# An LSTM over gathered neighbours: the tail rows of every second step copied one by one by SyncE

**Trace summary.** One profiled execution on the slowest core, in us unless ns is written; L12 is line 12 of the kernel. 1 busy time (PEld: TensorE's weight loads), 2 busy tenths in 40 slices (PEclk: granted clock), 3 DMA queues, 4 the chain that ended last, 5 costly groups with the idle time before them and its releaser, 6 DMA issues.

```text
span 2054.3 us, 34463 instructions
## 1 busy us (share of the span) xinstructions
PE 1904.2 (93%) x11178; PEld 1540.9 (75%) x11178; DVE 1369.8 (67%) x2292; ACT 1456.1 (71%) x2547; POOL 1517.1 (74%) x1598
## 2 busy tenths in 40 slices
PE   8899999999999999999879999999999999999998
PEld 3478777777777777777667778777778777777777
DVE  8777666666666666666556666666666666666665
ACT  4667777777777777777667777777777777777764
POOL 4677777777777777777777777777777777777773
PEclk9999999999999999999989999999999999999999
DMA  7566767767766766667677776767777776676775
GB/s 262 195 207 211 211 210 211 210 211 211 210 211 210 212 209 211 211 210 212 203 213 205 208 203 201 210 204 207 204 202 209 203 204 206 204 207 204 200 211 169
DMA packets 165546, 426.88 MB, mean 208 GB/s; under 512 B 47497, under 2 KB 60126, under 8 KB 165514
## 3 DMA queue, kind: packets, MB, share of 16 engines
q0 software_dynamic: 136064, 405.08, 66.5%
q1 hardware_dynamic: 29300, 21.14, 3.3%
q10 hardware_dynamic: 150, 0.27, 0.0%
HBM read 410.28 MB, written 16.00 MB: 208 GB/s over the span
## 4 chain that ended last, share of the span: by engine, by line
POOL 58%; issue 20%; PE 12%; DMA 5%; DVE 4%; POOLq 1%; ACT 1%; SPq 0%; DVEq 0%; ACTq 0%
POOL rows L376 55%; PE ps L500 5%; DMA rows<-gate_table,step_idx 4%; POOL tail_rows L363 2%; PE ps L515 2%; PE ps L514 2%; PE ps L513 2%; DVE rows L731 1%; PE ps L568 1%; POOLq L373 0%; DVE h_lo L848 0%; DVE x_sb L787 0%; DVE moments L692 0%; DVE stats L685 0%; ACT cell L625 0%
## 5 line engine op out<-in xcount | busy, mean ns | idle before, releaser
L376 POOL DMA_INDIRECT rows<-gate_table,step_idx x1512 | 1432.4, 947 | 464.3 <-issue 448.7
L500 PEld LDWEIGHTS ps<-ident,rows 128*128 128x128 f32 x6024 | 689.9, 142 | 278.0 <-issue 151.7
L500 PE MATMUL ps<-ident,rows 128*128 128x128 f32 x6024 | 805.8, 277 | 98.9 <-DMA rows<-gate_table,step_idx 89.2
L617 ACT ACTIVATE ps<-ps,bias_cols 128x512 f32<-128x512 f32 (+1 forms) x1235 | 776.7, 634 | 122.5 <-PE ps L515 107.2
L513 PE MATMUL ps<-h_hi,w_hh_hi 128*128 128x512 f32 x1488 | 649.8, 437 | 0.0
L515 PE MATMUL ps<-h_hi,w_hh_lo 128*128 128x512 f32 x1488 | 589.6, 396 | 0.0
L514 PE MATMUL ps<-h_lo,w_hh_hi 128*128 128x512 f32 x1488 | 588.1, 395 | 0.0
L653 ACT ACTIVATE tanh_c<-cell 128x512 f32<-128x512 f32 x416 | 252.1, 606 | 392.6 <-DVE cell L829 384.4
L843 DVE TENSOR_TENSOR ps<-ps,tanh_c 128x512 f32<-128x512 f32 x372 | 260.3, 700 | 281.9 <-ACT tanh_c L653 281.9
L823 DVE TENSOR_TENSOR ps<-ps,cell 128x106 f32<-128x106 f32 (+1 forms) x403 | 268.5, 666 | 208.8 <-ACT ps L617 208.7
L515 PEld LDWEIGHTS ps<-h_hi,w_hh_lo 128*128 128x128 f32 x1488 | 280.4, 188 | 65.1
(11 more groups left out here) (56 smaller groups left out, 358.2 us busy)
## 6 DMA issues: line engine op xcount, KB each, us to landing
rows<-gate_table,step_idx POOLq DMA_INDIRECT x1512, 3.6
gate_table<-rows SPq DMA_DIRECT2D x48, 256.0 KB, 2.0
out<-x_sb SPq DMA_DIRECT2D x12, 256.0 KB
x_sb<-x SPq DMA_DIRECT2D x3, 768.0 KB, 8.5
step_idx<-steps SPq DMA_DIRECT2D x64, 24.5 KB
x_sb<-x SPq DMA_DIRECT2D x1, 512.0 KB, 5.6
tail_rows<-gate_table,step_idx POOLq DMA_INDIRECT x32
cell<-x,step_idx POOLq DMA_INDIRECT x24, 3.4
```

The costliest lines, as they stand in the source:

```text
L376: pool.indirect_dma_start(rows[:, slot, j, :], None, table, bass.IndirectOffsetOnAxis(ap=step_idx[:, s, g * TPG + j:g * TPG + j + 1].bitca ...
L500: last = nc.tensor.matmul(ps[:, base + q, j * P:j * P + m], src[:, q * hid:(q + 1) * hid], ident[0:m, 0:m], start=(j == 0), stop=first_ste ...
L617: return nc.scalar.activation(ps[:, 4 * (k % 2) + q, 0:width(b.group(k))], ps[:, 4 * (k % 2) + q, 0:width(b.group(k))], ACT.Sigmoid, bias= ...
```

**Old kernel.**

| | before |
|---|---|
| time, median of 3 | 2056.0 us |
| profiled execution: its time, its span | 2056.6 us, 2054.3 us |
| TensorE matmul busy | 1904.2 us (93%) |
| GpSimd busy | 1517.1 us (74%) |
| ScalarE busy | 1456.1 us (71%) |
| VectorE busy | 1369.8 us (67%) |
| chain that ended last, by engine | POOL 58%, issue 20%, PE 12%, DMA 5% |
| granted TensorE clock, mean | 0.989 |

**Reference program.**

```python
h = jnp.maximum(_layernorm(x, axis=-1), 0.0)          # x: (6250, 128)
x = x + _L0_gnn_ref(h, edge_index, w_ih, w_hh, b_ih, b_hh, w_lin, b_lin)
...
# _L0_gnn_ref, deg = 200000 // 6250 = 32
seq = x[col].reshape(n, deg, d)
def step(carry, x_t):
    h, c = carry
    gates = x_t @ w_ih.T + h @ w_hh.T + b
    i, f, g, o = jnp.split(gates, 4, axis=-1)
    c = jax.nn.sigmoid(f) * c + jax.nn.sigmoid(i) * jnp.tanh(g)
    h = jax.nn.sigmoid(o) * jnp.tanh(c)
    return ((h, c), None)
h_last = ...                                          # state after 32 steps
return h_last @ w_lin.T + b_lin
```

**Patch.** In the odd steps of the second batch GpSimd no longer gathers the tail rows. SyncE loads the 106 indices of such a step into one partition, reads them into registers eight at a time, and issues one transfer of one row (2 KB) for each; the first 53 rows behind the index load of the even step, the other 53 behind that of the odd step. TensorE waits for all 106 of them. The tail rows of even steps stay with GpSimd.

```diff
+LOADED = 8
...
+            def odd_tail(b, i, part):
+
+                if part == 0:
+                    sp.dma_start(tail_idx[:, :], tail_steps[bass.ds(2 * i + 1, 1), :]).then_inc(tail_idx_loaded, 16)
+                    sp.wait_ge(tail_idx_loaded, 16 * (i + 1))
+                    wait_from_one(sp, tail_used, 2 * i)
+                    sp.sem_inc(odd_tails_cleared, 1)
+                r0, r1 = part * tail // 2, (part + 1) * tail // 2
+                for c0 in range(r0, r1, LOADED):
+                    c1 = min(c0 + LOADED, r1)
+                    _, at = nc.values_load_multi_w_load_instructions(
+                        tail_idx[:, c0:c1], engines=[mybir.EngineType.SP],
+                        min_val=0, max_val=n_nodes - 1,
+                        skip_runtime_bounds_check_because="the row's address is checked by the DMA itself")
+                    for r, node in zip(range(c0, c1), at):
+                        sp.dma_start(tail_rows[r:r + 1, 1, :], table[bass.ds(node, 1), :]
+                                     ).then_inc(tail_landed[1], 16)
+
             def load_steps(b, i):
...
                     sp.dma_start(step_idx[:, s, :], steps[bass.ds(t, 1), :, :].rearrange("a p n -> p (a n)")
                                  ).then_inc(idx_loaded[s], 16)
-
+                    if b.tail_group in b.groups:
+                        odd_tail(b, i, s)
+
+            for k in range(4):
+                sp.wait_ge(table_stored[k], 16 * len(range(k, n_tiles, 4)))
             passes(sp, load_steps)
...
                         pool.sem_inc(gathers_cleared, 1)
+                    if b.is_tail(k) and s == 1:
+                        continue
                     if b.is_tail(k):
...
                     if is_tail:
-                        pe.wait_ge(tail_landed[s], 16 * (i + 1))
+                        pe.wait_ge(tail_landed[s], 16 * (1 if s == 0 else tail) * (i + 1))
...
+        "tail_steps": np.ascontiguousarray(steps[:, :, -1]),
```

More of the change, by code:

```diff
@@ L81, in splits, with lstm_gnn @@
         return self.split0 + 2 * self.full_width * i + self._full(k)
-def lstm_gnn(nc, x, steps, w_ih_t, w_hh_t, b_ih, b_hh, w_lin_t, b_lin, out):
+def lstm_gnn(nc, x, steps, tail_steps, w_ih_t, w_hh_t, b_ih, b_hh, w_lin_t, b_lin, out):
     n_nodes, dim = x.shape
@@ L147, in lstm_gnn @@
         tail_rows = sb("tail_rows", [P, 2, gates])
+        tail_idx = sb("tail_idx", [1, P], I32)
         cell = sb("cell", [P, GROUPS + 2, W])
@@ L194, in lstm_gnn @@
         tail_used = sem("tail_used")
+        tail_idx_loaded = sem("tail_idx_loaded")
+        odd_tails_cleared = sem("odd_tails_cleared")
         gathers_cleared = sem("gathers_cleared")
```

**Estimate beforehand.** GpSimd was taken to bound the second batch: removing 16 x 1.87 = 29.9 us, less a little for TensorE's waits, gains about 26 us, thus 2030 us, with 8 chances in 10 for 2022 to 2140 us.

**After the run.** The kernel after takes 2137.9 us (median of four runs, 2137.27 to 2138.88) against 2055.6 us (2054.63 to 2057.07) for the kernel before in the same runs: a ratio of 1.04, 95% interval 1.0384 to 1.0416. It is slower by 82 us. The profiled execution took 2138.9 us, its span is 2137.0 us.

What follows compares the result with a forecast made beforehand.

Steps and rivals of the forecast that it cites:

- What was taken away: Second batch, GpSimd's queue: removing 16 odd-step tail gathers of 1.87 us saves 29.9 us, all on the path.
- the 4 us that were set aside for TensorE's waits: Second batch: a little of the 29.9 us is lost to TensorE's own waits, leaving a gain of about 26 us.
- What was added: Idle SyncE takes 106 one-row copies and 14 index reads per two steps; they hide if below 0.58 us a copy.
- a bound of 0.58 us for each copied row: SyncE's room per copy, index reads and address arithmetic included: a 61.9 us pass of two steps over 106 copies.
- The rival: SyncE at 0.7 us a copy delays step indices for GpSimd: pass 74 us, kernel about 2220 us; slower had 0.34.
- the gain: Whole kernel: faster by over 0.2%, about 26 us expected, with a chance of 0.6.
- the transfers themselves would not disturb: Second batch: the small extra traffic finds the engines for transfers about 70% used.

**Why the prediction was wrong.**

**What was taken away was right.** The forecast was that GpSimd sets the pace of the second batch, that 16 tail gathers of 1.87 us would leave its queue, and that nearly all of the 29.9 us would show in the time. With the 106 copies of a pass replaced by one transfer of fixed rows the kernel took 2026.6 us, 29.0 us less than before. At most 0.9 us of it was lost: of the 4 us that were set aside for TensorE's waits, nearly all were not needed.

**What was added was mis-sized; this is the step that failed.** The forecast compared SyncE with a bound of 0.58 us for each copied row, its share of index reads and arithmetic included, said that it had no row to price it by, and took the copies to stay below. They cost 69.4 / 106 = 0.65 us, as one pass of the trace shows. SyncE then needs 69.4 us for a pass in which GpSimd would need 61.9 us, and it becomes the limit: in 900 us of the batch it waits 11.8 us in all. That is the main cause of the slower kernel. Between the run with one transfer and the kernel after, a pass grows from 61.9 to 69.4 us in twelve of the thirteen passes of the loop, and from 63.4 to 81.4 us in the first, together by 109 us; the kernels are 111 us apart. The trace before does hold a part of the price, SyncE's issue of a step's indices:

```profile
L308 SPq DMA_DIRECT2D step_idx<-steps x63: 327/333/457, 67.4 to 1970.3; - x63
```

Taken for the issue of one copy, 0.33 us would have left 0.25 us of the bound for all the rest. The copies' issue then took 0.23 us. No row of that trace has a read of indices.

**What made up the excess was not foreseen.** The copies alone are within the bound: 0.41 us each, 43.5 us a pass. The reads of the indices into registers add 18.4 us (the gap at the turn of the loop, the wait for the indices and the rest 7.5 us), and seven of the 14 are slow: they start at elements 53, 61 and so on, and take 1.93 us for eight indices, where a read from a multiple of eight takes 0.79 us. With nothing changed but the split, at row 56 so that every read starts at a multiple of eight, the median read took 0.783 us and the kernel 2046.4 us, 91.5 us less than after the change. So the slow reads are the larger part of the excess, but not all of it: without them a pass still takes 63.6 us, 0.60 us for each row. A slow read of five indices took 1.34 us, so three more indices cost 0.59 us, 0.2 us each; an aligned read of five took 0.79 us like one of eight. The Trainium skill, "Runtime: NRT & Kernel Launch", section "Instruction fetch mechanics", puts the runtime's own loads of registers at about 200 ns for each register; the slow reads, here of indices in SBUF, agree with that at 0.2 us for each further index, the aligned ones do not, at 0.1 us for each of eight.

**The rival was the right one, and its price too high.** The slower outcome was described as SyncE falling behind and the step indices coming late for GpSimd, at 0.7 us a copy and 2220 us. This is what happened, at 0.65 us and 2137.9 us. It was given 0.34 of the chances, less than the gain. With the copies sent to a slot that nobody reads, and all tails gathered by GpSimd again, the kernel still took 2138.5 us: late step indices alone are enough, and TensorE's wait of about 9 us a pass for tail rows, in the kernel after, adds nothing that shows: without that wait the time is the same within 1 us.

**That the transfers themselves would not disturb was right.** With all 106 copies of a pass kept, but only two reads and the same eight rows copied again and again, the kernel took 2027.4 us, within 1 us of the run with one transfer.

With the split at row 56 the kernel gains only 9 us of the 29, because a pass of SyncE still takes 63.6 us where GpSimd needs 61.9 us; what of the remaining work could be taken out was not tried.

**What to carry to other kernels.**

Before work is moved to an idle engine, count the engine's whole pass with it, instruction by instruction, and set it against the pass of the engine that is relieved: an idle engine is not a free one, and a price without a row in the profile deserves an even chance of either sign, above all where the bound is near. Look also at what stands behind the new work in the same queue, here the indices for the engine that was to be relieved. Where indices are read into registers in groups of eight, let every group start at a multiple of eight (other sizes were not tried), and count the cost of reads apart from that of the transfers.

**What the runs showed of the hardware that was not expected.**

- A read of eight 4-byte indices into SyncE's registers took 0.79 us, at the median, from an element that is a multiple of eight, and 1.93 us from elements 53, 61 and so on. From a multiple of eight the number of indices hardly mattered (five took 0.79 us, two 0.90 us); from the others five took 1.34 us. Only these starts were compared; whether a smaller alignment would do was not tried.
- A register-addressed copy of one 2 KB row costs SyncE 0.41 us from one to the next, of which the issue itself is 0.23 us and 0.07 us are the address arithmetic and a move; the rest are gaps of 0.03 to 0.05 us between instructions.
- SyncE executed nothing for 2.39 us at the turn of the longer loop, and one instruction queue of the page (q14) went from 16 packets to 88. With 12 of the 14 reads of a pass left out, and most of the address arithmetic with them, the loop is shorter: about 0.3 us passed at its turn, and the queue had 21 packets. The Trainium skill, "Runtime: NRT & Kernel Launch", section "Instruction fetch mechanics", says that a taken branch to a target outside the fetched window waits for a fetch; the gap and the packets agree with that, and so does their absence with the shorter loop. At which length the gap begins was not tried, and with the split at row 56, in a loop of as many copies and reads, it was 3.42 us.
- 1,696 more transfers of 2 KB left the full gathers of GpSimd at 947 ns each; with most of the reads left out, the kernel with these transfers was within 1 us of the kernel that has 16 transfers of 212 KB instead.
